# Scales, zero points and indices prepared at the start, maxima's halves on GpSimd, and the post-attention chain by single tiles

### Which function is being tuned?

```python
def _bitlinear(x, w):                     # rows to 8 bits, w to -1, 0, 1 times its mean
    return jnp.einsum('...i,oi->...o', _act_quant(x), _weight_quant(w))
# attention: q, k, v = _bitlinear(layernorm(x), Wq/Wk/Wv); rope on q and k
attn = jax.nn.softmax(jnp.einsum('bgrqd,bgkd->bgrqk', qg, k) * scale, axis=-1)
out = _bitlinear(jnp.einsum('bgrqk,bgkd->bgrqd', attn, v).reshape(b, s, HIDDEN), Wo)
# xattn: q1, q2 = fake_quant(x1), fake_quant(x2)  (round(x/s + z), clip 0..255, minus z, times s)
return jnp.matmul(q1, q2)
# ffn: W[k,n] = scales[g_idx[k],n] * (w4[k,n] - (z4[g_idx[k],n] + 1))
h = jax.nn.silu(xf @ Wg) * (xf @ Wu)
out = h @ Wd
# the layer
x = _layernorm(x + attn(x)); x = _layernorm(x + xattn(x, ctx)); x = _layernorm(x + ffn(x))
```

### What was edited?

- Scales, zero points, indices and the row codes are loaded first, ahead of x and the weights or on ScalarE's queue, and the largest scales and their powers of two (scale_power) are worked out at the start. The two quantised weight loads and the down weights follow once the scales are split; the context is loaded without waiting for a step.
- The three 16-bit parts of the scales come from TensorE: a product with a diagonal of powers, minus the parts found so far, into PSUM (split), from which ScalarE casts 32 rows each. GpSimd's two subtractions of the scales and five passes of ScalarE are replaced by these three casts.
- The index matrices are made in two stretches early on GpSimd, and the clearing of the stack of heads (clear) writes minus one beside the keys in a wider pass.
- max_end, which splits the row maxima into two 16-bit halves, moves from VectorE to GpSimd, with a second buffer of maxima (mrow).
- The ten steps behind the attention, each for both tiles of a sample, become twenty, each for one tile, in the same order of steps.
- Context steps, values and one-hot transposes are placed elsewhere in the plan; the lead of the maxima over the scores is 7 slots instead of 6, and the weight units, the chain and the feed-forward steps have other slots. The restacking of sample 1's heads (restack) goes behind the first maxima.

```diff
 def post_steps(b):
 
-    return [(k, b) for k in ("attn_max", "attn_round", "attn_T", "attn_proj", "attn_ln", "ln_round", "ln_T",
-                             "ctx_mm", "ctx_ln", "x2_T")]
+    return [[(k, (b, u)) for u in range(TPB)] for k in ("attn_max", "attn_round", "attn_T", "attn_proj", "attn_ln", "ln_round",
+                                                        "ln_T", "ctx_mm", "ctx_ln", "x2_T")]
 
 
 SLOTS = B * SETS * PAIRS
-MAX_LEAD = 6
-SPLIT_END_AT = 6
+MAX_LEAD = 7
+CTX_FIRST = 2
 CTX_REST_AT = 4
-UNPACK_UP = (11, 13)
-UNPACK_GATE = (0, 3)
-GU_SLOTS = 17
-
-POST_FIRST = 2
-POST_END = 8
-DOWN_FIRST = 7
-FFN_FIRST = 8
+BETWEEN_AT = 0
+BETWEEN_STEP = 2
+RESTACK = 0
+UNPACK_UP = (5, 12)
+UNPACK_GATE = (0, 4)
+GU_SLOTS = 21
+
+POST_FIRST = 1
+POST_END = 9
+DOWN_FIRST = 5
+FFN_FIRST = 10
 FFN_EARLY = 8
 
-FILL = (2, 1, 1, 3, 0, 1, 0, 1, 1, 2)
+FILL = (2, 1, 1, 3, 0, 1, 0, 1, 1, 1)
...
-    plan = [("const", 0), ("wsum", 0), ("ln1_stats", 0), ("ln1", 0), ("xqT", 0), ("xqT", 1), ("ln1_stats", 1),
-            ("wscale", 0), ("ln1", 1)] + ctx[:3] + [("xqT", 2)] + ctx[3:4] + [("xqT", 3)] + ctx[4:10] + \
-           [("weights", 0), ("rowscale", 0), ("rowscale", 1), ("indices", 0)]
-    ctx = ctx[10:]
-    between = [("v", t) for t in range(TILES)] + [("onehots", n) for n in range(3)]
+    plan = [("const", 0), ("index", 0), ("ints", 0), ("idents", 0), ("scale_power", 0), ("ln1_stats", 0), ("scale_power", 1),
+            ("ln1_a", 0), ("scale_power", 2), ("wsum", 0), ("split", 0), ("ln1_b", 0), ("onehotT", (0, 4)), ("xqT", 0), ("xqT", 1),
+            ("ln1_stats", 1), ("wscale", 0), ("split", 1), ("onehotT", (4, 19)), ("ln1_a", 1), ("ln1_b", 1), ("clear", 0)] + ctx[:CTX_FIRST] + \
+           [("split", 2), ("xqT", 2), ("xqT", 3), ("weights", 0), ("rowscale", 0), ("rowscale", 1)]
+    ctx = ctx[CTX_FIRST:]
+    between = [("onehots", n) for n in range(3)] + [("v", t) for t in range(TILES)]
     for b in range(B):
         for c in (QKC - 1, *range(QKC - 1)):
-            plan += [("qk", (b, c))] + between[:1]
-            between = between[1:]
-            if (b, c) in ((1, QKC - 4), (1, QKC - 3), (1, QKC - 2)):
-                plan += [("scale_power", c - (QKC - 4))] + ctx[:1]
-                ctx = ctx[1:]
+            plan += [("qk", (b, c))] + ctx[:1]
+            ctx = ctx[1:]
+            if b == 0 and c in (0, QKC - 2):
+                plan += [("restack", (0, int(c > 0)))]
...
+        extra[RESTACK + g].append(("restack", (1, g)))
     for z, step in spread([("unpack", (0, c)) for c in range(DC)], *UNPACK_GATE):
         extra[z].append(step)
     gather = gather_units()
     gu, down = gather[:6 * 4], gather[6 * 4:]
     half = SLOTS // B
-    for z, step in spread(gu, 0, GU_SLOTS) + spread(post_steps(0), half + POST_FIRST, half + POST_END) + \
+    for z, step in spread(gu, 0, GU_SLOTS) + spread(sum(post_steps(0), []), half + POST_FIRST, half + POST_END) + \
             spread(down, max(GU_SLOTS, half + DOWN_FIRST), SLOTS):
...
+        if n >= BETWEEN_AT and n % BETWEEN_STEP == 0:
+            plan += between[:1]
+            between = between[1:]
+        if n >= CTX_REST_AT:
+            plan += ctx[:1]
+            ctx = ctx[1:]
         plan += [step for at, step in unpack_up if at == n]
+    plan += between + ctx
...
+            sp.dma_start(ident[:, :], cst[:, 0:P]).then_inc(in_cst, 16)
+            sp.dma_start(s_f32[0:96, :], sc_all).then_inc(in_sc, 16)
             sp.dma_start(state[:, 0:TPB, :], xt[:, 0:TPB, :]).then_inc(in_x[0], 16)
             sp.dma_start(gb[:, 0, :], ln_w.partition_broadcast(P)).then_inc(in_gb, 16)
             sp.dma_start(gb[:, 1, :], ln_b.partition_broadcast(P)).then_inc(in_gb, 16)
-            sp.dma_start(ident[:, :], cst[:, 0:P]).then_inc(in_cst, 16)
             sp.dma_start(w_raw, wT).then_inc(in_w, 16)
             sp.dma_start(state[:, TPB:, :], xt[:, TPB:, :]).then_inc(in_x[1], 16)
             sp.dma_start(wo_raw, woT).then_inc(in_wo, 16)
             sp.dma_start(scal[:, :], qscal).then_inc(in_s, 16)
             sp.dma_start(shift[:, :], shifts).then_inc(in_s, 16)
-            sp.dma_start(gix[:, :], gidx).then_inc(in_s, 16)
-            sp.dma_start(is_gu, cst[:, 4 * P + 2 * S:4 * P + 2 * S + 2]).then_inc(in_s, 16)
-            sp.dma_start(zq[96:P, :], zq_all).then_inc(in_sc, 16)
-            sp.dma_start(rowcode[:, :, :], cst[:, P + 2 * S:4 * P + 2 * S]).then_inc(in_s, 16)
+            for b in range(B):
+                sp.dma_start(ctx_raw[:, b, :, :], ctx[:, b, :, :]).then_inc(in_ctx[b], 16)
+            for j in range(SET):
+                sp.dma_start(trig[j::SET, :, :].rearrange("d a t -> d (a t)"), cst[0:DH, P:P + 2 * S]).then_inc(in_trig, 16)
+            sp.wait_ge(s_summed, 3)
+            sp.dma_start(packed[0], qg).then_inc(in_q, 16)
+            sp.dma_start(packed[1], qu).then_inc(in_q, 16)
+            sp.dma_start(packed_down[:, :, :], qd).then_inc(in_qd, 16)
...
+                if kind == "split":
+                    pe.wait_ge(power_ready, 1)
+                    if i > 0:
+                        pe.wait_ge(s_split, i)
+                    for n0, nn in PIECES:
+                        last = pe.matmul(scale_sum[0:96, n0:n0 + nn], power_diag[0:96, :], s_f32[0:96, n0:n0 + nn],
+                                         start=True, stop=(i == 0))
+                        for n in range(i):
+                            last = pe.matmul(scale_sum[0:96, n0:n0 + nn], take_off[0:32 * n + 32, n, :],
+                                             s_rows[0:32 * n + 32, n0:n0 + nn], start=False, stop=(n == i - 1))
+                    last.then_inc(s_summed, 1)
...
-                    act.activation(s_f32[0:96, :], s_f32[0:96, :], ACT.Copy, scale=row_power[0:96, :]).then_inc(s_powered, 1)
-                    act.wait_ge(s_powered, 1)
-                    act.activation(s_rows[0:32, :], s_f32[0:32, :], ACT.Copy).then_inc(s_split, 1)
-                    act.activation(s_part[0:96, :], s_f32[0:96, :], ACT.Copy).then_inc(s_split, 1)
-                if kind == "split_end":
-                    act.wait_ge(s_rest_ready, 1)
-                    act.activation(s_rows[32:64, :], s_rest[32:64, :], ACT.Copy).then_inc(s_split, 1)
-                    act.activation(s_part[64:96, :], s_rest[64:96, :], ACT.Copy).then_inc(s_split, 1)
+                    rows = slice(32 * i, 32 * i + 32)
+                    act.wait_ge(s_summed, i + 1)
+                    act.activation(s_rows[rows, :], scale_sum[rows, :], ACT.Copy).then_inc(s_split, 1)
...
+                if kind == "max_end":
+
+                    s, q = i
+                    pool.wait_ge(bank_free, max_items[s, q, PAIRS - 1] + 1)
+                    if s >= 1:
+                        pool.wait_ge(abank_done, taken["maxT", s - 1, s - 1])
+                    done(pool.tensor_copy(mhalf[:, q, 0, :], mrow[:, q, s % 2, :]))
+                    pool.tensor_tensor(mhalf[:, q, 1, :], mrow[:, q, s % 2, :], mhalf[:, q, 0, :], ALU.subtract).then_inc(m_ready, 1)
+                    pool.wait_ge(m_ready, TPB * s + q + 1)
...
+                if kind == "clear":
+
+                    done(pool.memset(qk_stack[4 * DH:P, :, HEADS:, :].rearrange("p b h t -> p b (h t)").bitcast(F32), NEG_PAIR))
+                    done(pool.memset(qk_stack[4 * DH:P, 0, 0:HEADS, :].rearrange("p h t -> p (h t)").bitcast(F32), 0.0))
+                    pool.memset(qk_stack[4 * DH:P, 1, 0:HEADS, :].rearrange("p h t -> p (h t)").bitcast(F32), 0.0).then_inc(rows_cleared, 1)
                     pool.wait_ge(rows_cleared, 1)
...
+                    link(dve.memset(take_off[0:64, :, :], 0.0))
+                    minus = [dve.tensor_scalar(take_off[32 * a:32 * a + 32, a, 32 * e:32 * e + 32],
+                                               ident[32 * a:32 * a + 32, 32 * a:32 * a + 32], -1.0, None, ALU.mult)
+                             for a, e in ((0, 1), (0, 2), (1, 2))]
+                    link(*minus)
...
+                    dve.tensor_scalar(power_diag[0:96, :], ident[0:96, 0:96], row_power[0:96, :], None, ALU.mult).then_inc(power_ready, 1)
...
+                    if pair == 0 and s >= 2:
+                        dve.wait_ge(m_ready, TPB * (s - 2) + q + 1)
+                    dve.tensor_reduce(mrow[:, q, s % 2, 2 * pair:2 * pair + 2],
                                       dve_bank[k][:, :].rearrange("p (e k) -> p e k", e=2), AX.X, ALU.max).then_inc(bank_free, 1)
-                if kind == "max_end":
-                    s, q = i
-                    dve.wait_ge(bank_free, ring.n)
-                    if s >= 1:
-                        dve.wait_ge(abank_done, taken["maxT", s - 1, s - 1])
-                    link(dve.tensor_tensor(mhalf[:, q, 0, :], mrow[:, q, 0, :], mrow[:, q, 0, :], ALU.max))
-                    dve.tensor_tensor(mhalf[:, q, 1, :], mrow[:, q, 0, :], mhalf[:, q, 0, :], ALU.subtract).then_inc(m_ready, 1)
-                    dve.wait_ge(m_ready, TPB * s + q + 1)
...
-                b = i
```

(88 more changed lines are left out.)

229 lines of the change are left out of this document (94 added, 135 removed).

### Where does the old version spend its time?

One profiled execution on the slowest core, in us unless ns is written; L12 is line 12 of the kernel. 1 busy time (PEld: TensorE's weight loads), 2 busy tenths in 40 slices (PEclk: granted clock), 3 DMA queues, 4 the chain that ended last, 5 costly groups with the idle time before them and its releaser, 6 DMA issues.

```text
span 315.1 us, 4153 instructions
## 1 busy us (share of the span) xinstructions
PE 216.0 (69%) x1360; PEld 122.9 (39%) x1372; DVE 204.4 (65%) x463; ACT 163.3 (52%) x263; POOL 104.9 (33%) x118
## 2 busy tenths in 40 slices
PE   0010675352868877785756895989888869999992
PEld 0010554200313232332322462656574335888640
DVE  0899777999987877888668555255256663433233
ACT  1379956690568765885263564586742502333200
POOL 1139999263145432440101132144332110222200
PEclk9999999655699999999769598999999996999999
DMA  6970284865000000000000000000000000000000
GB/s 210 376 286 0 88 309 113 127 150 62 0 4 0 1 0 3 0 2 3 1 0 1 0 2 1 3 0 2 0 1 2 0 34 2 33 2 0 3 33 33
DMA packets 7717, 14.90 MB, mean 47 GB/s; under 512 B 1680, under 2 KB 4656, under 8 KB 7184
## 3 DMA queue, kind: packets, MB, share of 16 engines
q1 hardware_dynamic: 7440, 14.37, 15.5%
q10 hardware_dynamic: 256, 0.26, 0.3%
HBM read 12.20 MB, written 2.36 MB: 46 GB/s over the span
## 4 chain that ended last, share of the span: by engine, by line
PE 41%; DVE 28%; ACT 13%; issue 9%; DMA 4%; POOL 2%; SPq 1%; DVEq 0%; POOLq 0%; ACTq 0%
PE dve_bank L773 17%; DVE mrow L1271 5%; PE dve_bank L796 5%; DMA region_a<-woT 4%; PE pv_bank L709 4%; PE pv_bank L796 3%; DVE region_a L1291 3%; PE dve_bank L640 2%; DVE mhalf L1279 2%; DVE mhalf L1278 2%; PE st_bank L685 2%; DVE stats L1088 2%; POOL rstd L1020 1%; PE dve_bank L733 1%; PE act_bank L754 1%
## 5 line engine op out<-in xcount | busy, mean ns | idle before, releaser
L773 PE MATMUL dve_bank<-tern,w_gu 128*128 128x256 f16 (+1 forms) x528 | 61.3, 277 | 2.3 <-DVEq L1373 1.7
L773 PEld LDWEIGHTS dve_bank<-tern,w_gu 128*128 128x128 f16 (+1 forms) x528 | 52.9, 102 | 11.7 <-DVEq L1373 2.5
L1271 DVE TENSOR_REDUCE mrow<-dve_bank 128x2 f32<-128x512 f32 x64 | 43.0, 687 | 12.8 <-PE dve_bank L640 10.6
L935 ACT ACTIVATE probs<-st_bank 128x1024 f32<-128x1024 f32 x32 | 32.7, 1023 | 29.1 <-PE st_bank L695 29.1
L1008 POOL TENSOR_TENSOR w_gu<-region_a,w_gu 128x512 f16<-128x512 f32 (+1 forms) x24 | 25.4, 1057 | 50.2 <-ACT w_gu L840 50.1
L640 PE MATMUL dve_bank<-qk_stack 128*128 128x256 f16 x128 | 27.9, 312 | 20.6 <-DVE mrow L1271 16.3
L1020 POOL TENSOR_TENSOR rstd<-mv,small 128x1 f32<-128x1 f32 x16 | 9.3, 579 | 83.6 <-DVE mv L1091 83.1
L568 PE MATMUL act_bank<-ident,tmp 128*128 128x128 bf16 x48 | 6.1, 268 | 36.9 <-DVE tmp L1179 25.6
L1369 DVE SCALAR_TENSOR_TENSOR trig<-trig,dve_bank 128x256 f32<-128x256 f32 (+1 forms) x22 | 9.3, 421 | 33.6 <-ACT trig L980 33.4
L1291 DVE TENSOR_TENSOR region_a<-nib,st_bank 128x512 f32<-128x512 bf16 (+2 forms) x35 | 22.5, 643 | 8.8 <-ACT nib L915 5.8
L640 PEld LDWEIGHTS dve_bank<-qk_stack 128*128 128x128 f16 x128 | 10.5, 104 | 39.6 <-DVE mrow L1271 25.3
(11 more groups left out here) (179 smaller groups left out, 414.6 us busy)
## 6 DMA issues: line engine op xcount, KB each, us to landing
w_gu<-ctx SPq DMA_DIRECT2D x2, 1024.0 KB, 12.1
region_a<-wT SPq DMA_DIRECT2D x1, 1536.0 KB, 9.9
qk_stack<-qk_scratch SPq DMA_DIRECT2D x8, 192.0 KB, 5.5
state<-x SPq DMA_DIRECT2D x2, 512.0 KB, 7.0
region_a<-woT SPq DMA_DIRECT2D x1, 1024.0 KB, 12.7
qk_stack<-qk_scratch SPq DMA_DIRECT2D x16, 64.0 KB, 2.2
out<-state SPq DMA_DIRECT2D x4, 256.0 KB, 2.0
packed_down<-qd SPq DMA_DIRECT2D x1, 768.0 KB, 7.7
```

Of the source, the lines that this page charges most:

```text
L773: last = pe.matmul(dve_bank[k][0:w, m * S:(m + 1) * S], lhs, rhs[:, c, tokens], start=(c == 0 and n == 0), stop=(c == DC - 1 and n == 2))
L935: act.activation(probs[:, n % 2, part * 4 * S:(part + 1) * 4 * S], st_bank[:, 2 * a:2 * a + 2, :].rearrange("p a n -> p (a n)"), ACT.Exp). ...
L1271: dve.tensor_reduce(mrow[:, q, 0, 2 * pair:2 * pair + 2], dve_bank[k][:, :].rearrange("p (e k) -> p e k", e=2), AX.X, ALU.max).then_inc(ba ...
```

### How long did it take before?

| | |
|---|---|
| median of 3 runs | 317.21 us (317.05 to 317.98) |
| profiled execution | 316.93 us, its span 315.1 us |
| busy | PE 216.0 (69%), PE weight load 122.9 (39%), DVE 204.4 (65%), ACT 163.3 (52%), POOL 104.9 (33%) |
| chain that ended last, by engine | PE 41%, DVE 28%, ACT 13%, issue 9%, DMA 4%, POOL 2% |
| costliest lines of that chain | L773 (gate and up products) 17%, L1271 (maxima) 5%, L796 (down products) 5%, DMA of woT 4% |

### What was expected?

VectorE, busy 122 us of the first 150, was taken to set the pace up to about 150 us. Gains of 6, 5, 1 and 3 us less 2 made 13, less about 3 taken back: 307 us, range 299 to 315.

### Did it help?

The kernel now needs 5.3% less time.

The changed kernel takes 300.86 us (median of 4 runs, 299.38 to 301.4) against 317.14 us (317.05 to 317.98): a ratio of 0.9471, interval 0.9442 to 0.95, 16.3 us less. The span of the profiled execution went from 315.1 to 297.6 us, 17.5 us less: the profiled execution of the changed kernel, 299.38 us, was the fastest of its four, so gains read from spans come out about 1 us larger than that of the medians.

The account below looks back on a forecast made before the run.

Parts of the forecast that it names:

- The halves of the maxima: Tiny instructions splitting the row maxima move from VectorE to GpSimd; 6 of their 11.4 us counted as gain.
- The early preparation: Scale reduction, power steps and zero points move into VectorE's idle time at the start: 5 us, before the related terms.
- loads and diagonals: At the start, scales loaded ahead of x and weights, and the added diagonals, cost minus 2 us.
- earlier clearing: Earlier indices and row clearing on GpSimd free the first maximum: plus 1 us.
- The diagonals add a little: The scale diagonals at the start add a little to the 1.4 us load delay, together minus 2 us.
- The load of the scales ahead of x and the weights: 0.5 MB of scales loaded first delays the layer norm and the weight sum by 1.4 us.
- The chain by single tiles: Behind the second sample's attention, the two halves overlap on different engines: plus 3 us of TensorE's 7 not busy.
- What ScalarE and the score banks take back: ScalarE, busy 97 us of the first 150, and the score banks take back about 3 of 13 us.
- The last 48 us stay: The last 48 us of the kernel were to stay as they were.

### Why was the prediction right in direction and too small in size?

The forecast was 307 us with a range of 299 to 315, and 300.86 us was measured; it had 10 us for 16.3 us. The main cause of the gain, its largest part, is one that it didn't price: the new places of the weight units, the maxima and the feed-forward steps in the plan, whose 32 slots hold one step of score products for ScalarE each (the maxima 7 slots ahead of the scores for 6, the gate and up units over 21 slots for 17, the down units from slot 21 for 23, the feed-forward steps from slot 26 for 24, the chain a slot wider at either end). With the old numbers put back alone, the changed kernel took 308.04 us, 7.2 us more; with the new numbers alone, the kernel before took 309.41 us, 7.4 us less. The prediction gave the new numbers no term. The trace before would have shown some room: from 140.74 to 180.06 us VectorE worked on no weight unit, while 24 of them stood in the stretch ahead, in which it was busy 71.47 of 81.56 us, and the down units stood in the one behind. The changed kernel has 7 units in the like stretch, from 137.02 to 175.20 us, and began its last maximum at 168.8 us instead of 193.7, ahead of the first feed-forward products, where the old numbers made TensorE wait 3.2 us for maxima. That the numbers together make 7 us was shown by the two runs. How they do it was not: the trace with the old numbers lost 3.7 us in the stage of the maxima and 3.9 us in the stage of the feed-forward products, while the kernel before gained 5.8 us in the first of these from the new ones, of which VectorE's shorter busy time was only 1.6 us and its shorter waits 4.2 us. The numbers were not tried one by one.

**The halves of the maxima.** The step was 6 us for taking 11.4 us of small instructions off VectorE. It was mis-sized: putting them back alone cost 1.0 us by the medians, which is not clear of the noise (2.4 us by the spans), and moving them alone in the kernel before gave 3.8 us. VectorE's busy time is not its share of the path: with it freed, its waits for the score products grew (10.5 us from 61 to 132 us in the changed kernel, 5.7 us with the small instructions put back), and in the kernel before, with them moved alone, from 6.2 to 9.1 us in the stage of the maxima, while the unpacking took over little of the hold (11.4 us to 12.6 with its shifts). That such instructions are held up was read rightly. The hold came from GpSimd: of the 32 small instructions in the kernel before, the nine that took over 0.17 us all began beside a GpSimd subtraction and ended 0.02 us after it, and with the two subtractions of the scales, 2.8 us each, cut to 8 columns, the kernel before took 312.88 us, 3.9 us less. The Trainium skill, "SBUF — State Buffer", Who interferes with whom, says that VectorE and GpSimd share a port pair, which one of them keeps for a whole instruction, and that a reduction never asks for it; the trace agrees, as VectorE's 64 reductions from PSUM all took 675 to 693 ns, whatever GpSimd did.

**The early preparation.** Its terms were 5 us of work moved into VectorE's idle start, less 2 us for loads and diagonals, plus 1 us for earlier clearing: 4 us. The sum agrees, since this part alone, with the other three undone, gave 3.4 us (its interval allows 2.5 to 6.6 us), but that is partly luck, as the reason was another. The first maximum moved by 1.1 us only. The projection steps took 12.0 us from first to last instead of 19.2 us, as forecast and more, but began 8.0 us later, because the scale products on TensorE (15.9 us for 18 fp32 matmuls) stood ahead of the second sample's transposes in its order. "The diagonals add a little" was the failed step. The load of the scales ahead of x and the weights, forecast at 1.4 us, cost less: VectorE's first layer norm step began at 8.46 us instead of 9.09, and ScalarE's weight sum at 13.15 instead of 12.69 us. What the part earned came mostly behind the first maximum (of 1.8 us between the profiled executions, 1.6 us from there to sample 0's last norm), where GpSimd's two subtractions of the scales no longer hold VectorE; that these are the reason is argued from the run that cut them, not tried within this part. The Trainium skill, "FP8 and Floating Point Precision", TensorE Precision Notes, says that a true fp32 product takes four passes through the array. The trace agrees: at full clock the fp32 matmuls of 512 columns in these products started 0.85 to 0.96 us apart, and 16-bit ones of 512 columns 0.22 us apart.

**The chain by single tiles.** The step was 3 us in the last chain. That chain, from its first row maximum to the gate and up products, took 34.88 us instead of 36.20, TensorE was still busy only 33.3 of 40 us there (33.1 before), and with each step done for both tiles again, and nothing else changed, the stretch from the last norm to the first feed-forward step of sample 1 was 0.3 us longer (40.6 for 40.3 us). But that run lost 3.8 us in all (304.63 us), 2.5 us of it in the stretch of sample 0's chain, at a granted clock of 0.84 of full speed instead of 0.98; TensorE's busy time there grew by 1.5 us for the same matmuls, so part of the 2.5 may be the clock. The size was right, by luck, and the place wrong. Why it pays more in the middle is read from the order of steps and was not tried by itself: there a step of the chain has attention steps before and behind it on every engine, so a wait for two tiles holds up those too.

**What ScalarE and the score banks take back.** The step was minus 3 us. No run measured it by itself; the longer waits for the score products behind the halves of the maxima are of this kind, and they stand in the small worth of that part.

**The end.** "The last 48 us stay" held: 49.12 and 49.37 us.

The losses of the three parts undone singly and the gain of the fourth alone make 1.0 + 3.8 + 7.2 + 3.4 = 15.4 of the 16.3 us, each with an uncertainty of 1 us or more.

### What carries over to other kernels?

Where a fixed order drives all engines, list for each kind of independent step the time of its first and last and look for a gap: a stretch with none of them beside one in which the engine is nearly full is a place to try them. Here the constants of the order were worth more than any other part of the change. An engine's busy time that goes away is priced by what would have ended its work next, not by its length. Before work is moved to the start, see what stands behind it in the order of the engine or queue that takes it, loads and stores included.

### What did the runs show of the hardware?

VectorE's small subtraction of 128x8, 0.17 us by itself, took 2.73 us while GpSimd's subtraction of 96x1376 ran, and ended 0.02 us after it; the unpacking of 128x1376 words took 3.02 instead of 0.93 us. Of the 32 such small instructions in the kernel before, the nine held ones (0.28 to 2.73 us) all began while a GpSimd subtraction ran and ended 0.02 us after it; the other 23 all began while GpSimd ran nothing and took 0.16 to 0.17 us. The hold works the other way too: in the changed kernel GpSimd's copy of 128x8, 0.19 us in the median, took 0.77 us from 78.61 to 79.38 us, beside an unpacking that VectorE began at 78.40 us and ended at 79.33 us. A matmul of 512 columns in fp32 started 0.85 to 0.96 us after the one before it at full clock, a 16-bit one 0.22 us.
